# Cross-attention and mixture-of-experts block: context handed over transposed, first residual added by VectorE

### What is the reference?

```python
x = x + xattn(layernorm(x), ctx, ctx, Wq, Wk, Wv, Wo)   # x, ctx: (32, 64, 128), 16 heads of 8
x = x + ffn(layernorm(x), ...)                          # gate, top 2 of 16 experts, shared expert

def xattn(query, key, value, Wq, Wk, Wv, Wo):
    q = apply_rope(einsum('btc,oc->bto', query, Wq))
    k = apply_rope(einsum('btc,oc->bto', key, Wk))
    v = einsum('btc,oc->bto', value, Wv)
    ...                                                 # scores, softmax, values, per head
    return einsum('btc,oc->bto', y, Wo)
```

### What was edited?

The host passes the context as channels by tokens. A group of it lands on chip as 128 x 512 and its columns are used directly as the stationary operand of the k and v projection, so the transpose of the context tile is gone, and ScalarE's copy out of PSUM is 128 columns wide where it was 256. In the projection the k and v matmul now comes ahead of the q matmul. A slot of the context is free again once its group is projected. The identity matmul of the output projection and ScalarE's copy are gone as well; VectorE adds the projection in PSUM and x in SBUF, and writes x, just ahead of its statistics in the same step.

```diff
-            cs = eb("cs", [P, CR * TG, C])
+            cs = eb("cs", [P, CR, CH])
-            xcT = eb("xcT", [P, 2, 2 * P])
+            xcT = eb("xcT", [P, 2, P])
...
-        c_v = ctx_in.rearrange("(g t p) c -> g p t c", g=G, p=P)
+        c_v = ctx_in.rearrange("c (g m) -> g c m", g=G)
...
             def load_c(g):
-                sp.wait_ge(T_done, (g - CR + 1) * TG)
-                slot = g % CR * TG
-                sp.dma_start(cs[:, slot:slot + TG, :], c_v[g]).then_inc(loaded_c[g], 16)
+                sp.wait_ge(qkv_done, (g - CR + 1) * TG)
+                sp.dma_start(cs[:, g % CR], c_v[g]).then_inc(loaded_c[g], 16)
...
-                a_.copy(xcT[:, i % 2], bank(i % 2)[:, 0:2 * P]).then_inc(xcT_ready, 1)
+                a_.copy(xcT[:, i % 2], bank(i % 2)[:, 0:P]).then_inc(xcT_ready, 1)
...
-            def store_x1(i):
-
-                act.wait_ge(wo_done, i + 1)
-                a_.copy(xs[:, i], bank(2 if i < own_w else 7)[:, 0:C]).then_inc(x1_ready, 1)
...
+            def store_x1(i):
+
+                dve.wait_ge(wo_done, i + 1)
+                v_.tensor_tensor(xs[:, i], bank(2 if i < own_w else 7)[:, 0:C], xs[:, i], ALU.add) \
+                  .then_inc(x1_ready, 1)
...
+                for i in tile_at(s, "store_x1"):
+                    store_x1(i)
                 for i in tile_at(s, "stats2"):
                     stats2(i)
...
-                if i % TG == 0:
-                    pe.wait_ge(loaded_c[i // TG], 16)
                 if i >= 2:
                     pe.wait_ge(xcT_ready, i - 1)
-                t_.transpose(bank(i % 2)[:, 0:P], xh[:, i % 2], ident)
-                t_.transpose(bank(i % 2)[:, P:2 * P], cs[:, i % (CR * TG)], ident).then_inc(T_done, 1)
+                t_.transpose(bank(i % 2)[:, 0:P], xh[:, i % 2], ident).then_inc(T_done, 1)
...
-                t_.matmul(bank(2 + i % 2)[:, 0:C], xcT[:, i % 2, 0:P], wq, start=True, stop=True)
-                t_.matmul(bank(2 + i % 2)[:, C:3 * C], xcT[:, i % 2, P:2 * P], wkv, start=True, stop=True) \
-                  .then_inc(qkv_done, 1)
+                if i % TG == 0:
+                    pe.wait_ge(loaded_c[i // TG], 16)
+                keys = cs[:, i // TG % CR, P * (i % TG):P * (i % TG) + P]
+                t_.matmul(bank(2 + i % 2)[:, C:3 * C], keys, wkv, start=True, stop=True)
+                t_.matmul(bank(2 + i % 2)[:, 0:C], xcT[:, i % 2], wq, start=True, stop=True).then_inc(qkv_done, 1)
...
-                t_.matmul(o, ident, xs[:, i], start=True, stop=False)
-                t_.matmul(o, yT[:, i % RB], wo, start=False, stop=True).then_inc(wo_done, 1)
+                t_.matmul(o, yT[:, i % RB], wo, start=True, stop=True).then_inc(wo_done, 1)
```

More of the change, by code:

```diff
@@ L370, in _ @@
             sp.dma_start(pa[:], pack_a).then_inc(loaded_a, 16)
-            sp.dma_start(cs[:, 0:TG, :], c_v[0]).then_inc(loaded_c[0], 16)
+            sp.dma_start(cs[:, 0], c_v[0]).then_inc(loaded_c[0], 16)
             for g in range(1, G):
@@ L374, in _ @@
                 if g < CR:
-                    sp.dma_start(cs[:, g * TG:(g + 1) * TG, :], c_v[g]).then_inc(loaded_c[g], 16)
+                    sp.dma_start(cs[:, g], c_v[g]).then_inc(loaded_c[g], 16)
             sp.dma_start(pb[:], pack_b).then_inc(loaded_b, 16)
@@ L724, in _ @@
                     hi_probs(i)
-                for i in tile_at(s, "store_x1"):
-                    store_x1(i)
                 for i in tile_at(s, "store_yT"):
@@ L1297 @@
     arrays = {
-        "in_x": f(x).reshape(TOK, C), "in_ctx": f(ctx_1024).reshape(TOK, C), "in_a": pack_a, "in_b": pack_b,
+        "in_x": f(x).reshape(TOK, C), "in_ctx": f(ctx_1024).reshape(TOK, C).T, "in_a": pack_a, "in_b": pack_b,
         "in_k": pack_k, "in_w1": up(L0_ffn_We1, L0_ffn_ws1), "in_w3": up(L0_ffn_We3, L0_ffn_ws3), "in_w2": w2,
```

### What did one profiled run look like?

One profiled execution on the slowest core, in us unless ns is written; L12 is line 12 of the kernel. 1 busy time (PEld: TensorE's weight loads), 2 busy tenths in 40 slices (PEclk: granted clock), 3 DMA queues, 4 the chain that ended last, 5 costly groups with the idle time before them and its releaser, 6 DMA issues.

```text
span 238.4 us, 4693 instructions
## 1 busy us (share of the span) xinstructions
PE 182.0 (76%) x1504; PEld 138.4 (58%) x1504; DVE 189.3 (79%) x510; ACT 157.3 (66%) x307; POOL 140.5 (59%) x148
## 2 busy tenths in 40 slices
PE   0754656866799877758666979985799999998952
PEld 0543545646466655547555857864568877885831
DVE  4799999997489999997988897999978557737831
ACT  8897999975599877876412853692275865747531
POOL 1736569976378888786512365442265765746570
PEclk9999979997589988995555697996799999999996
DMA  6940150532014000000000142203033073135401
GB/s 207 344 163 4 44 88 1 88 59 39 1 23 74 5 1 2 3 4 0 0 3 0 34 151 85 93 6 129 5 96 128 16 225 118 47 106 175 156 11 44
DMA packets 29784, 16.55 MB, mean 69 GB/s; under 512 B 18784, under 2 KB 25088, under 8 KB 29760
## 3 DMA queue, kind: packets, MB, share of 16 engines
q1 hardware_dynamic: 29760, 16.25, 23.8%
HBM read 12.90 MB, written 1.18 MB: 59 GB/s over the span
## 4 chain that ended last, share of the span: by engine, by line
DVE 42%; PE 31%; issue 11%; POOL 9%; DMA 2%; ACT 2%; SPq 1%; POOLq 1%; DVEq 0%
PE ps L1168 7%; PE ps L1170 6%; PE ps L1169 6%; DVE mx L817 6%; DVE yt L835 5%; DVE x2n L853 4%; DVE G L964 3%; POOL rs L469 3%; PE ps L1092 3%; POOL Gl L534 2%; DVE U L957 2%; PE ps L1066 1%; POOL rstd L462 1%; DVE Vh L794 1%; DVE stat L842 1%
## 5 line engine op out<-in xcount | busy, mean ns | idle before, releaser
L534 POOL TENSOR_TENSOR Gl<-G,Gh 128x512 fp32r<-128x512 f32 x36 | 51.5, 1441 | 43.0 <-ACT Gh L686 40.9
L686 ACT CAST Gh<-G 128x512 fp32r<-128x512 f32 x36 | 22.3, 620 | 28.5 <-DVE G L964 26.2
L514 POOL TENSOR_TENSOR shared<-shared 128x1024 f16<-128x1024 f32 x16 | 34.0, 2130 | 10.9 <-ACT shared L639 10.8
L957 DVE SCALAR_TENSOR_TENSOR U<-ps,pb,sil 128x512 f32<-128x512 f32 x32 | 23.9, 745 | 16.1 <-POOL Gl L534 13.1
L674 ACT ACTIVATE sil<-ps,pb 128x512 f32<-128x512 f32 x36 | 24.8, 688 | 11.8 <-PE ps L1170 11.2
L964 DVE TENSOR_TENSOR G<-W,U 128x512 f32<-128x512 f32 x32 | 28.5, 890 | 4.5 <-DMA W<-c_rows 3.5
L817 DVE TENSOR_REDUCE mx<-ps 128x8 f32<-128x512 f32 x32 | 20.9, 688 | 5.8 <-PE ps L1066 5.5
L631 ACT ACTIVATE shared<-ps 128x512 f32<-128x512 f32 x32 | 17.9, 595 | 6.8 <-PE ps L1092 6.4
L1168 PE MATMUL ps<-x2h,w3h 128*128 128x512 f32 x36 | 15.2, 423 | 4.9 <-DVE U L957 4.9
L1168 PE MATMUL ps<-Gh,w2h 128*128 128x512 f32 x36 | 15.5, 430 | 3.5 <-POOL Gl L534 3.5
L469 POOL TENSOR_TENSOR rs<-rt 128x256 f32<-128x256 f32 x16 | 11.6, 727 | 11.0 <-DVE rt L782 10.7
(11 more groups left out here) (141 smaller groups left out, 564.5 us busy)
## 6 DMA issues: line engine op xcount, KB each, us to landing
W<-c_rows SPq DMA_DIRECT2D x64, 128.0 KB, 2.9
QM<-stq SPq DMA_DIRECT2D x16, 128.0 KB, 2.7
shared<-in_w SPq DMA_DIRECT2D x3, 576.0 KB, 6.5
xs<-in_x SPq DMA_DIRECT2D x4, 256.0 KB, 5.6
cs<-in_ctx SPq DMA_DIRECT2D x4, 256.0 KB, 4.1
out<-ob SPq DMA_DIRECT2D x4, 256.0 KB, 3.1
pa<-in_a SPq DMA_DIRECT2D x1, 512.0 KB, 4.5
QM<-mneg SPq DMA_DIRECT2D x16, 4.0 KB, 1.8
```

The costliest lines, as they stand in the source:

```text
L514: g_.tensor_tensor(Pl[:, i % 2], P32[:, i % 2], Ph[:, i % RP], ALU.subtract).then_inc(pl_ready, 1)
L534: g_.tensor_tensor(Gl[:, u % 2], G32[:, u % 2], Gh[:, u % 3].bitcast(F32), ALU.subtract) \
L957: v_.scalar_tensor_tensor(out=dst[:, u % 2], in0=bank(pair_of(u)[0] + 1), scalar=pb[:, B_B3 + j:B_B3 + j + 1], in1=sil[:, u % 2], op0=ALU. ...
```

### What were the times without the change?

| what | before |
| --- | --- |
| time | 241.99 us |
| profiled execution: its own time, its span | 240.23 us, 238.4 us |
| TensorE matmuls busy | 182.0 us (76%) |
| VectorE busy | 189.3 us (79%) |
| ScalarE busy | 157.3 us (66%) |
| GpSimd busy | 140.5 us (59%) |
| chain that ended last, by engine | VectorE 42%, TensorE 31%, issue 11%, GpSimd 9% |

### Did it help?

New time over old: 1.0156, so slower.

The changed kernel takes 245.26 us (median of 11 runs, 243.26 to 246.86); the kernel before, over 10 runs, 241.99 us. The ratio is 1.0156, with a 95% interval of 1.0113 to 1.0199: 1.6% slower, within the 2% band. Ratios here leave out runs more than 1.5% above their kernel's fastest one, so a median of all runs can stand a little off what a ratio gives.

The account below looks back on a forecast made before the run. The prediction took VectorE to bound both stretches, 14 to 44 and 84 to 132 us: 241.99 - 0.5 + 3.3 + 0.7 = 245.5 us, and closing waits on TensorE take that to 245.2 us, range 242.0 to 247.4 us.

Parts of the forecast that it names:

- VectorE bounds the middle and the additions are paid there: From 84 to 132 us VectorE is busy for 42.77 of 48 us; eleven of 16 tiles pay the addition in full, 3.3 us.
- lie beside the chain: In the middle, the matmul and the copy that vanish are off VectorE's chain and give nothing back.
- a shorter filling of the pipeline: Early stretch: the first tile saves about 0.2 us for the transpose and 0.1 us for the copy, within 0.5 us off.
- gaps of VectorE that close: Early stretch, 14 to 44 us: some of VectorE's 2 us of gaps may close, within the 0.5 us off.
- half hidden in five tiles behind GpSimd's subtraction: Middle: in about five tiles the addition falls partly into the second normalisation's stall; half is counted, 0.7 us.
- a few waits on TensorE that close: Last term of the sum: closing waits on TensorE take the time from 245.5 to 245.2 us.
- The strongest way to the other side: ScalarE paces the early tiles, 0.25 us gained for each of 16; half the additions hidden; 240.5 us, no chance of its own.

### Why the prediction's time was right, and several of its steps wrong

**The main cause.** The change is slower because it gives VectorE 16 additions in the stretch where VectorE is the engine without room: from the first division to the experts (65 to 147 us) it is busy for 74 of 81 us and TensorE for 60. Each runs for 0.29 us and holds the next instruction for 0.32 us, since the statistics behind it wait for its result: 5.2 us in all. Moving the residual alone made the kernel 2.8% slower (interval 2.1 to 3.5%). One more addition per tile, with no work taken from TensorE or ScalarE, made it 1.3% slower (0.3 to 2.3%), at 0.21 us each, since the next instruction did not wait for its result. Against the kernel with only the context handed over transposed, which has the same number of matmuls, the changed kernel with a useless matmul in place of the identity matmul costs about 1.9%, or 4.5 us (give or take 2.7). The profiles agree: from the first division to the experts the kernel before took 75.2 us, the changed one 81.2 us, and still 80.0 us with the useless matmul. So the step that VectorE bounds the middle and the additions are paid there held.

**A second cause, which the prediction had ruled out.** It said that the identity matmul and ScalarE's copy lie beside the chain and their removal gives nothing either way. With the identity matmul alone removed, and nothing given to VectorE, the kernel was 1.4% slower (0.7 to 2.1%), about 3.4 us. The granted clock of TensorE from 86 to 106 us went from 0.91 to 0.61, and VectorE waited 0.69 us for the matmuls of the values where it had not waited before; three neighbouring steps of VectorE took 4.06, 4.07 and 4.06 us where they had taken 3.40, 3.97 and 3.41. By the Trainium skill, "TensorE: Matmul & The Clock Gate", the section "What's actually happening", the clock gate goes by how busy TensorE has been of late, and the default is the lower level of 1.2 GHz. These traces agree: without the identity matmul the clock fell at about 94 us, where it had held until about 108. That the clock carries the loss is argued from these rows; it was not set by itself. How much of it there is in the whole change is open. The same three steps took 4.05, 4.17 and 4.07 us in the changed kernel, so there the addition costs next to nothing on top, and the two causes overlap. And a useless matmul put back into the changed kernel raised the clock from 84 to 92 us from 0.59 to 1.00 without shortening VectorE's steps there; its loss was 0.8% (0.2 to 1.5%) where the change's was 1.6% (1.1 to 2.0%), and these intervals overlap.

**The early part.** The prediction took 0.5 us off for a shorter filling of the pipeline, by a transpose of 0.2 us and a copy of 0.1 us, and for gaps of VectorE that close. That step failed. From 10 us to almost 54 us VectorE's instructions start at the same times in both profiles, to within some 0.02 us (its first row maximum at 44.80 us in both): VectorE bounds that stretch. Yet with the context handed over transposed alone the kernel was 1.1% faster (0.1 to 2.0%), 2.6 us, and the gain appears later, between 55 and 68 us. There the granted clock from 58 to 68 us was 1.00 where the kernel before had 0.54, and the first division came 3.4 us earlier. With a useless transpose put back in its place the difference from before was -0.25% (-0.9 to +0.4%), the clock 0.75 and the first division 2.4 us later again. So the middle value is five times what was forecast, and it comes from another place; that the clock is the reason is supported by these rows and not shown alone.

**The middle.** The additions were estimated at 0.30 us and half hidden in five tiles behind GpSimd's subtraction, 4.0 us in all. The run time was right (0.29 us), the spacing of 0.32 us was missed. The trace has seven normalisations that GpSimd's subtraction stretches, not five, and only some reach 2.01 us. About 4.5 us are measured, give or take 2.7, so the size is right, but no run can tell how much hid. Where two additions did hide, it was in waits for TensorE: the kernel before waited 0.42 and 0.65 us for the matmuls of the values ahead of the divisions at 108.72 and 112.89 us, and in the changed kernel both waits are gone, and the steps that end in these divisions take 4.51 and 4.18 us against 4.59 and 4.17 us. So the term "a few waits on TensorE that close", 0.3 us, was right in kind; these two come to 1.1 us.

**The sum.** -0.5 and +4.0 us were forecast, with a further -0.3; measured apart are -2.6 us (-4.8 to -0.3) for the context and +6.7 us (5.0 to 8.4) for the residual. The forecast of 245.2 us meets the median of 245.26 us because the gain and the loss were both taken too small and their errors cancel. That closeness is luck.

**The strongest way to the other side**, ScalarE as the true pace of the early tiles and the additions half hidden, which would have ended at 240.5 us, is refuted: ScalarE's busy time from 14 to 44 us fell from 27.98 to 26.54 us and no tile came sooner up to 54 us, and the addition alone cost 2.8%.

### What carries over to other kernels?

Read first which engine has no gaps in the stretch: moving work onto it costs the spacing from start to start, which is more than the run time if the next instruction waits for the result (0.32 us there, against 0.21 us if it doesn't). Taking work from an engine that waits does not have to help, and can cost: leaving out the identity matmuls alone made the kernel 1.4% slower here. Look at the granted clock by window before and after, not at matmul counts, and then at whether the bounding engine's steps changed with it. And undo a two-part change part by part, as here 2.6 us gained and 6.7 us lost lay under a net of 3.8.

### What did the runs show of the hardware that was not expected?

- Taking 16 identity matmuls away raised the time by 1.4%, with the granted clock from 86 to 106 us at 0.61 instead of 0.91.
- Where the lower clock falls can matter more than how much of it there is: the kernel with the context alone had a granted clock of 0.77 from 14 to 44 us, where VectorE bounds and nothing is lost, and 1.00 from 58 to 68 us, where VectorE waits for TensorE; the kernel before had 0.94 and 0.54, and was 1.1% slower. In the changed kernel a clock of 1.00 instead of 0.59 from 84 to 92 us left VectorE's three steps at 3.86, 2.66 and 3.86 us against 3.85, 2.67 and 3.94.
- A 128x128 normalisation on VectorE that takes 0.34 us at its shortest took up to 2.29 us beside a subtraction of 2.1 us on GpSimd, and ended 0.09 us after it (103.65 and 103.56 us). The profile counts that wait as busy time.
- The same VectorE addition costs the next instruction 0.32 us if that waits for the result and 0.21 us if it doesn't.
